# Neighbourhood attention of the fourth layer: values summed by query blocks over four column groups, six head buffers, collections on two semaphores

## The diff under test

In D, the values product is cut into one matmul for each key tile and block of 128 queries, 24 in a head instead of 10, and block b adds up in column group b mod 4, instead of by half of the queries and parity of the key tile. So a head needs one copy from PSUM (by ScalarE) and no addition by VectorE, and is collected as in the other layers, with the blocks put in their places by the DMAs' access pattern. D gets six buffers for queries and keys: two more lie in the tiles that C uses for its relative positions, and are filled with their constant rows after C. In C and D the collections no longer wait for one another; two semaphores count them in turn.

```diff
-OUT_IN = {"A": 16 * (1 + QT), "C": 16 * (1 + QT), "D": 16 * 2 * NHF}
+OUT_IN = 16 * (1 + QT)
+BUFS = {"A": NBUF, "C": NBUF, "D": NBUF + 2}
...
+def operands(m, L, h):
+
+    u = h % BUFS[L]
+    return (m.qs[u], m.ks[u]) if u < NBUF else (m.rl[u - NBUF], m.rl[u - NBUF + 2])
...
 def collected(m, L, h):
 
     if L == "A":
-        return m.h.o_in[h % 2], OUT_IN[L] * (h // 2 + 1)
-    return m.h.o_in_pool, collected_before(L) + OUT_IN[L] * (h + 1)
+        return m.h.o_in[h % 2], OUT_IN * (h // 2 + 1)
+    return m.h.o_in_pool[h % 2], collected_before(L) + OUT_IN * (h // 2 + 1)
...
-    def seen_by(parity, f):
-
-        return [t for t in range(parity, NT, 2) if queries[t][0] < (f + 1) * HF and sum(queries[t]) > f * HF]
+    def seen_by(b):
+
+        return [t for t in range(NT) if queries[t][0] <= b * P < sum(queries[t])]
+
+    def blocks_of(i):
+
+        even, odd = [[(t, b) for b in range(queries[t][0] // P, sum(queries[t]) // P)] for t in (2 * i, 2 * i + 1)]
+        return even + odd[2:] + odd[:2]
...
-            pt = m.pt[unit % PTB][:, parity * nq:(parity + 1) * nq]
-            for f in range(NHF):
-                lo, hi = max(q0, f * HF), min(q0 + nq, (f + 1) * HF)
-                if lo < hi:
-                    g, tiles = 2 * parity + f, seen_by(parity, f)
-                    last = nc.tensor.matmul(m.px[32 * g:32 * g + 32, h % 2, lo - f * HF:hi - f * HF],
-                                            m.vo[:, t, VW * h:VW * h + VC], pt[:, lo - q0:hi - q0],
-                                            start=t == tiles[0], stop=t == tiles[-1], skip_group_check=True)
-        last.then_inc(s.pt_used, 1 if L == "D" else 2)
+        if L == "D":
+            for t, b in blocks_of(i):
+                q0, nq = queries[t]
+                at, g, tiles = t % 2 * nq + b * P - q0, b % QT, seen_by(b)
+                last = nc.tensor.matmul(m.px[32 * g:32 * g + 32, h % 2, b // QT * P:(b // QT + 1) * P],
+                                        m.vo[:, t, VW * h:VW * h + VC], m.pt[unit % PTB][:, at:at + P],
+                                        start=t == tiles[0], stop=t == tiles[-1], skip_group_check=True)
+            last.then_inc(s.pt_used, 1)
+            return
...
-        nc.scalar.activation(m.odd[h % 2][:], m.px[64:P, h % 2, :], ACT.Copy).then_inc(s.odd, 1)
+        if h >= 2:
+            act.wait_ge(*collected(m, L, h - 2))
+        nc.scalar.activation(m.os[h % 2][:], m.px[:, h % 2, 0:QF], ACT.Copy).then_inc(s.os, 1)
...
-        nc.vector.tensor_tensor(m.sum[h % 2][:], m.px[0:64, h % 2, :], m.odd[h % 2][:], ALU.add).then_inc(s.os, 1)
...
-    if L != "A" and (L, h) != ("C", 0):
-        eng.wait_ge(landed, collected_before(L) + OUT_IN[L] * h)
     eng.wait_ge(s.os, h + 1)
...
+    for q in range(QT):
+        o, oc = m.os[h % 2][32 * q:32 * q + HD, :], m.oc[HD * i:HD * (i + 1), c, :]
+        if L == "D":
+            eng.dma_start(oc.rearrange("p (t q n) -> p t q n", q=QT, n=P)[:, :, q, :],
+                          o.rearrange("p (t n) -> p t n", n=P)).then_inc(landed, 16)
+        else:
+            eng.dma_start(oc[:, q * QF:(q + 1) * QF], o).then_inc(landed, 16)
...
-        if left == 0 and 1 <= h and h - 1 + NBUF < NH:
+        if L == "D" and n in (steps + 2, 2 * steps + 2):
+            load(NBUF + n // (2 * steps + 2))
+        if left == 0 and 1 <= h and h - 1 + BUFS[L] < NH:
             sp.wait_ge(s.st_ps, 2 * steps * h)
-            load(h - 1 + NBUF)
+            load(h - 1 + BUFS[L])
...
-            for qs in m.qs:
+            for qs in m.qs + m.rl[0:2]:
                 sp.dma_start(qs[0:POS, :].bitcast(F32), m.far[:].bitcast(F32)).then_inc(m.far_in_qs, 16)
+            for ks in m.rl[2:4]:
+                sp.dma_start(ks[0:POS, :].bitcast(F32), m.hot[0:POS, :].bitcast(F32)).then_inc(m.far_in_qs, 16)
+                sp.dma_start(ks[ROW_M:ROWS, :].bitcast(F32), m.ones[:].bitcast(F32)).then_inc(m.far_in_qs, 16)
```

More of the change, by code:

```diff
@@ L152, in __init__ @@
         self.stored = [sem(f"stored{i}") for i in range(2)]
-        self.heads = [sem(f"heads{i}") for i in range(NBUF)]
+        self.heads = [sem(f"heads{i}") for i in range(BUFS["D"])]
         self.nm_in = [sem(f"nm_in{i}") for i in range(2)]
         self.o_in = [sem(f"o_in{i}") for i in range(2)]
-        self.o_in_pool = sem("o_in_pool")
+        self.o_in_pool = [sem(f"o_in_pool{i}") for i in range(2)]
 class AttentionSignals:
@@ L173, in __init__ @@
         self.pt_used = sem(f"{L}_pt_used")
-        self.odd = sem(f"{L}_odd")
         self.os = sem(f"{L}_os")
@@ L319, in allocate @@
         m.pt = [sb(attn, f"pt{i}", [P, N]) for i in range(PTB)]
[L320 to L323, removed]
+        m.os = [sb(attn, f"os{i}", [P, QF]) for i in range(2)]
         m.oc = sb(attn, "oc", [CP, NC, N])
@@ L344, in allocate @@
         with ExitStack() as relative:
-            m.rl = [sb(relative, f"rl{i}", [WIDE, N], F32R) for i in range(NBUF)]
+            m.rl = [sb(relative, f"rl{i}", [P, N], F32R) for i in range(NBUF)]
             m.qb = [sb(relative, f"qb{i}", [BR, N], BF16) for i in range(NBUF)]
@@ L538, in spans, with heads_in @@
     return keys, queries
-def heads_before(L):
-    return sum(HEAD_IN[K] for K in ATTN[:ATTN.index(L)]) * NH // NBUF
+def heads_in(L, h):
+    earlier = sum(HEAD_IN[K] for K in ATTN[:ATTN.index(L)]) * NH // NBUF if h % BUFS[L] < NBUF else 0
+    return earlier + HEAD_IN[L] * (h // BUFS[L] + 1)
+def operands(m, L, h):
+    u = h % BUFS[L]
+    return (m.qs[u], m.ks[u]) if u < NBUF else (m.rl[u - NBUF], m.rl[u - NBUF + 2])
 def stored_before(L):
@@ L556, in collected_before @@
 def collected_before(L):
-    return sum(OUT_IN[K] for K in ATTN[1:ATTN.index(L)]) * NH
+    return OUT_IN * NH // 2 * (ATTN.index(L) - 1)
 def collected(m, L, h):
     if L == "A":
-        return m.h.o_in[h % 2], OUT_IN[L] * (h // 2 + 1)
-    return m.h.o_in_pool, collected_before(L) + OUT_IN[L] * (h + 1)
+        return m.h.o_in[h % 2], OUT_IN * (h // 2 + 1)
+    return m.h.o_in_pool[h % 2], collected_before(L) + OUT_IN * (h // 2 + 1)
 def relatives(L, n):
@@ L725, in spread @@
             for t in range(f * NT // 2, (f + 1) * NT // 2):
-                last = nc.tensor.matmul(out[0:CP, t * P:(t + 1) * P], m.sel[:, t, :], m.rdn[c][:],
+                row = NT // QT * (t % QT) + t // QT if L == "D" else t
+                last = nc.tensor.matmul(out[0:CP, t * P:(t + 1) * P], m.sel[:, row, :], m.rdn[c][:],
                                         start=True, stop=True)
@@ L752, in arrived @@
     def arrived(h):
-        pe.wait_ge(m.h.heads[h % NBUF], heads_before(L) + HEAD_IN[L] * (h // NBUF + 1))
+        pe.wait_ge(m.h.heads[h % BUFS[L]], heads_in(L, h))
     def relative(h, axis):
@@ L774, in scores @@
         out = claim(("scores", n))
-        qs, ks = m.qs[h % NBUF], m.ks[h % NBUF]
+        qs, ks = operands(m, L, h)
         if i == 0:
@@ L785, in scores @@
             if h == 0 and L == "D":
-                pe.wait_ge(m.far_in_qs, 16 * NBUF)
+                pe.wait_ge(m.far_in_qs, 16 * (NBUF + 6))
         for f in range(2):
@@ L824, in weights @@
                 last = nc.tensor.matmul(m.wps[:, f, 0:nq], m.hot[:, t * P:(t + 1) * P],
-                                        m.rl[h % NBUF][:, q0:q0 + nq], start=False, stop=True)
+                                        m.rl[h % NBUF][0:WIDE, q0:q0 + nq], start=False, stop=True)
             last.then_inc(s.st_ps, 1)
-    def seen_by(parity, f):
-        return [t for t in range(parity, NT, 2) if queries[t][0] < (f + 1) * HF and sum(queries[t]) > f * HF]
+    def seen_by(b):
[3 more added lines that the diff above has]
+        return even + odd[2:] + odd[:2]
     def values(h, i):
@@ L842, in values @@
                 pe.wait_ge(s.nm, h + 1)
[L843 to L852, removed]
-            pt = m.pt[unit % PTB][:, parity * nq:(parity + 1) * nq]
-            for f in range(NHF):
-                lo, hi = max(q0, f * HF), min(q0 + nq, (f + 1) * HF)
-                if lo < hi:
-                    g, tiles = 2 * parity + f, seen_by(parity, f)
-                    last = nc.tensor.matmul(m.px[32 * g:32 * g + 32, h % 2, lo - f * HF:hi - f * HF],
-                                            m.vo[:, t, VW * h:VW * h + VC], pt[:, lo - q0:hi - q0],
-                                            start=t == tiles[0], stop=t == tiles[-1], skip_group_check=True)
-        last.then_inc(s.pt_used, 1 if L == "D" else 2)
+        if L == "D":
[7 more added lines that the diff above has]
+            return
+        for t in (2 * i, 2 * i + 1):
+            pt, v = m.pt[(unit - 1 + t % 2) % PTB], m.vo[:, t, VW * h:VW * h + VC]
+            for q in range(QT):
+                last = nc.tensor.matmul(m.px[32 * q:32 * q + 32, h % 2, 0:QF], v,
+                                        pt[:, q * QF:(q + 1) * QF], start=t == 0, stop=t == NT - 1,
+                                        skip_group_check=True)
+        last.then_inc(s.pt_used, 2)
     for n in steps_in(plan):
```

(21 more changed lines are left out.)

## The program it belongs to

```python
def _L3_conv_ref(x, w_qkv, w_out):
    B, H, W, D = x.shape                    # 8, 32, 32, 192
    e = D_HEAD                              # 16
    nh = D // e                             # 12 heads
    K = KERNEL                              # 7
    qkv = (x @ w_qkv).reshape(B, H, W, 3, nh, e)
    ...
    kg = k[:, :, ih[:, :, None, None], iw[None, None, :, :], :]
    scores = jnp.einsum('nhije,nhiajbe->nhijab', q, kg)
    attn = jax.nn.softmax(scores.reshape(B, nh, H, W, K * K), axis=-1)
    attn = attn.reshape(B, nh, H, W, K, K)
    vg = v[:, :, ih[:, :, None, None], iw[None, None, :, :], :]
    o = jnp.einsum('nhijab,nhiajbe->nhije', attn, vg)
    o = jnp.transpose(o, (0, 2, 3, 1, 4)).reshape(B, H, W, D)
    return o @ w_out
```

## The kernel as it stood

| what | value |
|---|---|
| time, median of 3 runs (lowest, highest) | 974.16 us (973.63, 976.78) |
| the profiled execution: its own time, span of its slowest core (7) | 972.01 us, 970.2 us |
| span of the eight cores, granted TensorE clock | 957.1 to 970.2 us, 0.894 to 0.909 |
| busy: PE, DVE, ACT, POOL | 86%, 63%, 44%, 23% |
| D: first transposed scores, last values begin at | 859.49 us, 953.96 us |
| window 880 to 900: PE busy, granted clock, DMA share, GB/s | 17.53 us, 1.00, 0.20, 61 |
| window 920 to 940: PE busy, granted clock | 18.56 us, 0.83 |
| D: TensorE went on after a wait for a head's keys at | 875.29, 882.78, 890.85, 905.66 us |

### Its profile

One profiled execution on the slowest core, in us unless ns is written; L12 is line 12 of the kernel. 1 busy time (PEld: TensorE's weight loads), 2 busy tenths in 40 slices (PEclk: granted clock), 3 DMA queues, 4 the chain that ended last, 5 costly groups with the idle time before them and its releaser, 6 DMA issues.

```text
span 970.2 us, 12090 instructions; the slowest of 8 cores (957.1 to 970.2 us)
## 1 busy us (share of the span) xinstructions
PE 834.6 (86%) x4694; PEld 430.9 (44%) x4694; DVE 609.4 (63%) x579; ACT 423.3 (44%) x718; POOL 226.2 (23%) x197
## 2 busy tenths in 40 slices
PE   7789999999968485965779599999999999778898
PEld 2445555543323231222214356676666643433343
DVE  3776777741758999899765386666656604345542
ACT  1316776772255253533222225556546550235551
POOL 3000009300007575566511001111211111002231
PEclk8959999999987678897799759999999999969989
DMA  4361222000015454555622340001100002432201
GB/s 103 119 193 32 62 84 69 23 7 7 0 40 126 128 125 131 126 127 120 128 55 92 127 173 28 29 31 47 36 29 29 5 7 47 141 133 63 63 24 41
DMA packets 28888, 71.55 MB, mean 74 GB/s; under 512 B 7616, under 2 KB 10728, under 8 KB 28832
## 3 DMA queue, kind: packets, MB, share of 16 engines
q1 hardware_dynamic: 24736, 67.48, 25.0%
q0 software_dynamic: 3456, 1.68, 0.7%
q10 hardware_dynamic: 640, 1.62, 0.5%
HBM read 46.95 MB, written 18.87 MB: 68 GB/s over the span
## 4 chain that ended last, share of the span: by engine, by line
PE 32%; DMA 9%; DVE 6%; ACT 2%; issue 1%; POOL 1%; SPq 1%; ACTq 0%; DVEq 0%; POOLq 0%
PE ring L819 7%; PE ring L789 5%; PE px L849 5%; PE ring L824 4%; DMA ks<-qk_split 4%; PE ring L766 3%; DMA oc<-os 2%; PE px L858 2%; DMA dts<-dt_rows 2%; DVE mx L1127 1%; PE px L1395 1%; PE ring L733 1%; PE ring L676 1%; DVE hs L1674 1%; PE ring L726 1%
## 5 line engine op out<-in xcount | busy, mean ns | idle before, releaser
L1127 DVE TENSOR_REDUCE mx<-ring 128x1 f32<-128x1024 f32 (+1 forms) x240 | 265.5, 1139 | 134.7 <-PE ring L789 134.2
L992 ACT ACTIVATE pt<-ring 128x512 f32<-128x512 f32 (+1 forms) x480 | 250.1, 572 | 155.3 <-PE ring L819 87.1
L819 PE MATMUL ring<-qs,ks 114*128 114x512 f32 (+1 forms) x480 | 185.8, 433 | 13.4 <-DMA qs<-nm 7.2
L789 PE MATMUL ring<-ks,qs 112*128 112x512 f32 (+1 forms) x480 | 153.1, 435 | 24.8 <-issue 12.3
L1726 POOL TENSOR_TENSOR hc<-hs,crep 128x1024 f32<-128x1024 f32 x47 | 114.4, 2438 | 187.8 <-DVE hs L1674 180.0
L1381 PE MATMUL ring<-duh,spread 96*128 96x512 f32 x192 | 80.3, 553 | 60.3 <-DVE hs L1674 59.3
L789 PEld LDWEIGHTS ring<-ks,qs 112*128 112x128 f32 x480 | 93.9, 212 | 79.5 <-issue 35.7
L819 PEld LDWEIGHTS ring<-qs,ks 114*128 114x128 f32 x480 | 87.4, 193 | 89.3 <-ACT pt L992 62.0
L1674 DVE TENSOR_TENSOR_SCAN hs<-dts,ring 128x1024 f32<-128x1024 f32 x48 | 109.7, 2286 | 18.3 <-ACT dts L1556 15.3
L849 PE MATMUL px<-pt,vo 128*32 128x256 f32 x1536 | 104.1, 389 | 0.0
L1381 PEld LDWEIGHTS ring<-duh,spread 96*128 96x128 f32 x192 | 43.0, 241 | 118.1 <-DVE hs L1674 88.6
(11 more groups left out here) (182 smaller groups left out, 788.3 us busy)
## 6 DMA issues: line engine op xcount, KB each, us to landing
dts<-dt_rows SPq DMA_DIRECT2D x46, 512.0 KB
qk_split<-hi SPq DMA_DIRECT2D x24, 384.0 KB, 4.6
qs<-qk_split SPq DMA_DIRECT2D x36, 192.0 KB
ks<-qk_split SPq DMA_DIRECT2D x36, 192.0 KB
qk_split<-lo SPq DMA_DIRECT2D x12, 384.0 KB, 9.3
qb<-q_parts SPq DMA_DIRECT2D x12, 192.0 KB
dt_rows<-xn ACTq DMA_DIRECT2D x4, 384.0 KB, 3.2
q_parts<-part SPq DMA_DIRECT2D x2, 576.0 KB, 5.6
```

Source lines behind the costliest of these rows:

```text
L789: last = nc.tensor.matmul(out[:, f * HF:f * HF + nk], qs[0:ROW_M, t * P:(t + 1) * P], ks[0:ROW_M, k0:k0 + nk], start=True, stop=True)
L819: last = nc.tensor.matmul(m.wps[:, f, 0:nq], ks[0:ROWS, t * P:(t + 1) * P], qs[0:ROWS, q0:q0 + nq], start=True, stop=L != "C")
L992: nc.scalar.activation(m.pt[g % PTB][:, f * nq:(f + 1) * nq], m.wps[:, f, 0:nq], ACT.Exp, scale=1.0 if L == "C" else HD ** -0.5).then_inc( ...
L1127: nc.vector.tensor_reduce(out, ps, AX.X, ALU.max).then_inc(s.mx_used, 1)
```

## Expected

It took TensorE's steps and the loads of heads to bound the fourth layer. A gain of 9 us, or partly the 20 if maxima pass loads, plus 0.5 at the end, less 2 for constants, gave 964 us, 952 to 972 at 8 in 10.

## On the chip

The kernel now needs 0.51% more time.

The kernel with the change took 979.81 us (median of 21 runs) against 974.55 us for the kernel before (21 runs): ratio 1.0051, 95% interval 1.0033 to 1.0068. The change made the kernel slower by half a per cent. The profiled execution took 977.92 us, its slowest core (5) 976.1 us. Single executions of this program are at times longer since the cores of one die run at a lower clock; the comparisons leave them out.

The account below looks back on a forecast made before the run.

Parts of the forecast that it names:

- The size of a step: Fourth layer: values take about 0.51 us, perhaps 0.6; a 1.61 us step falls by 0.25, 12 us over 48 steps.
- That the loads hold the pace: Fourth layer: loads follow one another, so heads start 7.5 to 8.1 us apart where four steps need 6.5.
- That maxima land behind a load: Fourth layer: maxima queued behind loads keep 7.7 us a head during loads six to eleven; gain 9 us, otherwise about 20.
- The constants: Between third and fourth layers: eight large copies instead of four, beside the third layer's last collection, cost some 2 us.
- My strongest way to a slower time: Short matmuls' starts eat the gain, maxima wait behind loads, copies delay third layer's end 4 us: 978 us; slower 0.06.
- The tail: End of the kernel: one copy instead of two dependent ones gains some 0.5 us.

## Review

### Why the prediction was wrong

I forecast 964 us, 952 to 972, with 0.86 for faster. It came out slower, 979.81 us.

**The main cause.** The two additional buffers for queries and keys in the fourth layer, and not the values product, made the kernel slower: with four buffers and all else of the change, it took 968.70 us, ratio 0.9942 to the kernel before; with six, 979.81 us, ratio 1.0051. They cost in two places. (C is the third layer, D the fourth; the maxima of a head are two rows that TensorE needs before its transposed scores.) The six copies that fill them with constants delay the last collection of C and let TensorE's clock fall (5.8 us; issued after that collection, the kernel took 974.04 us). And the loads that they allow early stand in front of the small transfers that carry the maxima; with them gone, the loop of D fell from 97.0 to 90.7 us. Both come on top of a load form that keeps 3 of 16 DMA engines busy: with each head's queries and keys loaded by six transfers of 16 rows instead of two of 3 x 16, nothing else changed, the kernel took 956.02 us.

**The size of a step: right.** I had the values at 0.51 to 0.6 us a step over four column groups, from 2 ns for each column of the longest group. They take 0.57 us instead of 0.77, and the step 1.41 instead of 1.61: 0.20 us where I reckoned with 0.25, so 9.6 us over 48 steps instead of 12.

**That the loads hold the pace: right.** The kernel before, with each head's load issued as six transfers of 16 rows and nothing else changed, took 958.25 us, and its loop in D 84.8 us instead of 93.5.

**That maxima land behind a load: right in kind, wrong in the sum.** This is the step that failed. I wrote that the pace "stays near 7.7 us a head while loads six to eleven run", and that the rest would be gain, some 9 us, since the last load is issued two heads earlier. Behind one load in each head that was nearly so: on the slowest core of each, heads 2 to 6 took 31.5 us, 7.9 a head, against 30.4 before, and from head 6 to the last copy 42.6 us instead of 48.6. What I put at nothing was the start, where three loads stood in front of one head's maxima. I took the loads of heads 4 and 5 as a gift. They were issued at 857.86 to 866.57, the load of head 6 at 871.55, and the maxima of head 2 at 875.28 behind all three; TensorE went on at 887.26. In the kernel before, head 2's transposed scores began 16.3 us after the stage's first (859.49 to 875.82); now, with shorter steps, 22.8 us after (864.46 to 887.26): 6.5 us lost, more than the 6.0 gained at the end. By medians of eight cores the waits for keys fell by 5.2 us, those for maxima rose by 14.6. A wait is moved, not removed, when what follows on the same queue is needed sooner than what was brought forward.

Two parts of this are shown apart. With the maxima on ScalarE's queue, their waits fell from 17.4 to 7.8 us, but they were still 4.7 us in flight and the loop gained 3.2 us only. With the maxima left on SyncE's queue and each load issued as six transfers, the waits were 5.1 us, most of it for the stage's first maxima, and the loop gained 20 us. So a small transfer suffers here from a load on three engines both behind it in a queue and beside it in another.

Why three engines: a load's rows come as three parts of 16, and the DMA share is 0.19 while hardly anything but loads runs, 3 of 16. The packet records show it too. From 880 to 885 there are three packets of 4 KB in flight at any time. A head's maxima go out as sixteen packets of 512 bytes, eight a row. Of those issued at 875.28, ten start at 876.63 to 877.50, and six, three of each row, only at 885.11 to 886.38. With the maxima on ScalarE's queue, ten start at 887.26 to 888.08 and six at 889.94 to 890.65. With each load as six transfers, all sixteen of one head start at 887.86 to 888.61. So the loads use the same three engines, and three packets of each row of maxima have to pass there.

The Trainium skill states on "DMA: Bandwidth & Descriptors", section "Why a DMA increments its semaphore by 16 and not by 1", that a transfer runs on the largest number up to 16 that divides the slowest dimension (other than 1) of both sides, and on the lowest-numbered engines. For 3 x 16 rows against 48 that is 3, and for 16 rows it is 16; the share of 0.19 and the loop's fall from 97.0 to 77.0 us agree with it. Which three of the sixteen they were, no run here shows. The Trainium skill says on the same page, in "Queues, rings and completion order", that each engine takes a packet from its queues in turn. That agrees with maxima that on a queue of their own are still 4.71 us in flight, but not the 11.19 us that they take behind three loads.

**The clock: left out.** I gave no price to TensorE's clock after a wait. From 865 to 870 the granted clock is 0.50, and a step at that level is 2.47 us (0.64 + 1.00 + 0.83, from 921.80) instead of 1.41. Steps at that level also follow the waits that end at 887.26, 903.07 and 918.75. In the loop TensorE stood 16.0 us instead of 7.0, and worked 81.6 us instead of 86.3: only 4.7 less, where the shorter steps alone give 9.6. The mean granted clock of the loop was 0.87 instead of 0.95 (medians of eight cores). So I estimate that the clock took some 5 us of the loop; no run tested it by itself.

**The constants: mis-sized.** I had 2 us for the eight large copies beside C's last collection, and it was 5.8. The collection itself came 3.0 us later (4.65 against 1.64). The rest went with the clock: TensorE stood 3.27 us, and 16 spreading matmuls took 3.70 us against 1.95, those of the projection 5.34 us for six against 1.90 for four. With the six copies issued later, the stand, the low clock and the delay were all gone. My strongest way to a slower time had named this delay, with 4 us, and the wait behind loads, and its 978 us is near the result; I gave it 0.06. That it came so near is in part luck: it also had the starts of the short matmuls eat the gain, which they did not (1.41 us a step).

**The tail, from D's last copy to the end: right.** 0.8 us less, where I had 0.5.

In sum, by medians of eight cores: 5.9 us lost between the layers and 3.5 in the loop, 0.8 gained in the tail, is 8.6; the spans differ by 5.3 (966.8 to 972.1), since the earlier layers of the profiled execution were 1.5 us shorter and medians of parts do not add up exactly. The measured difference of times is 5.3 us.

### What to carry to other kernels

Before buffering deeper, look at what shares the queue with the loads: a small transfer that is needed soon waits for every load issued ahead of it, and more prefetch makes that longer. Look at the DMA share while a load is alone in flight; if it is a small fraction of 1, try first to cut the transfer along its outer dimension. Here that took 20 us from the loop, and a change of the queue 3.2. And what fills a new buffer has a price where it is issued, above all beside a small transfer that the next stage waits for.

### What the runs showed of the hardware

- A load of 3 x 16 rows of 4 KB, twice, held its reader for some 8 us (8.27 us from the last issue in one chain). Such loads moved 77 to 79 GB/s at a DMA share of 0.19, as three packets of 4 KB at a time, 159 ns each. As pieces of 16 rows, 64 KB each, they landed in 2.5 us a piece, at the same position in the queue.
- Two transfers of one row each took 4.71 us on ScalarE's queue, while loads of 3 x 16 rows ran on SyncE's. A queue of their own did not keep these small transfers free of the large ones. Where each load was six transfers, they took 2.75 us on SyncE's queue itself.
- After a stand of TensorE of 3.27 us ahead of the spreading matmuls, the granted clock was 0.50 from 810 to 819; where that stand was 0.22 us, it stayed at 1.00.
- Splitting two transfers into six costs SyncE 2.6 us of issuing instead of 1.4 for a head, and the pace did not suffer from it here.
